# Layer 2's sums in a graph network: orders within a turn rewritten, activations two groups ahead, destination rows stored transposed

### What does this kernel compute?

```python
# layer 1: GraphConv, relu; then x = layernorm(x + out)
agg = segment_sum(h[src], dst) * rsqrt(deg_in)[:, None]
out = relu(agg @ weight + bias)
...
# layer 2; then x = layernorm(x + out)
h = elu(batchnorm_train(concat([x[row], edge_attr]) @ W1 + b1))
sums = segment_sum(h, col)
agg = sums / maximum(cnt, 1)[:, None]
z = concat([x, agg]) @ W2 + b2
out = elu(batchnorm_train(z))
```

### What was edited?

In `loop_f`:

- VectorE works on y and a of a group first, and only then on the Exp part (`f_low`) and, after the statistics, the ELU sum (`f_sum`) and the degree (`f_degree`) of the next group.
- ScalarE does Exp and Relu two groups ahead, at the turn's end, and the degree's root one group ahead.
- TensorE does the sums over edges first, then the transposes of the next rows, then (new) the transposes of the last turn's normalised rows (`f_back`), then the product of the next rows and the message product of the next group.
- SyncE loads table 0 of the next group once y is done, and table 1 once s is done, on a semaphore of its own; before, both loads waited for s. It stores the rows transposed, to `xdT_dram`, a turn late, and the plain store to `xd_dram` is gone. The rows of the group's boundary are read before the last of these stores.

In `loop_g` the rows are loaded transposed; the seven transposes, the copy out of PSUM and the store of the transposed rows are gone. `each_lagged` is `each_group` with a `first` argument.

```diff
--- before.py
+++ after.py
...
@@ -459,39 +468,51 @@
             for u in (0, 1):
                 sp.wait_ge(p1_x[u], 16 * (NG // 2 + 1))
             def d1_load(q):
-                wait(sp, d1["s"], d1["s"].prev(q))
                 sp.dma_start(XM[:, :, :], table_view(0, q, CW)).then_inc(d1_p, 16)
-                sp.dma_start(scratch(1), table_view(1, q, D)).then_inc(d1_p, 16)
-
-            def loop_f(q, i, u, more):
+
+            def d1_load1(q):
+                sp.dma_start(scratch(1), table_view(1, q, D)).then_inc(d1_q, 16)
+
+            def d1_store(q):
+                wait(sp, d1["T2c"], d1["T2c"].done(q))
+                sp.dma_start(xdT_dram[bass.ds(q, 1), :, :].rearrange("a p c -> p (a c)"), WK[:, 0, :]).then_inc(d1_st, 16)
+
+            def loop_f(q, i, u, first, more):
+                if more:
+                    wait(sp, d1["y"], d1["y"].done(q))
+                    d1_load(q + 1)
                 agg_store(2, q, i, u, D)
-                if more:
-                    d1_load(q + 1)
-                wait(sp, d1["x2"], d1["x2"].done(q))
-                sp.dma_start(xd_dram[bass.ds(q, 1), :, :].rearrange("a p c -> p (a c)"), WK[:, 3, :]).then_inc(d1_st, 16)
-
+                if not first:
+                    d1_store(q - 1)
+                if more:
+                    wait(sp, d1["s"], d1["s"].done(q))
+                    d1_load1(q + 1)
             d1_load(0)
-            each_group(sp, loop_f)
+            d1_load1(0)
+            each_lagged(sp, loop_f)
             boundary(2, D)
+            d1_store(EG - 1)
             sp.wait_ge(d1_st, 16 * EG)
-            sp.wait_ge(bd_sc, 48)
             def d2_load(q, u):
-                wait(sp, d2["T"], d2["T"].prev2(q))
-                sp.dma_start(WK[:, u, :], xd_dram[bass.ds(q, 1), :, :].rearrange("a p c -> p (a c)")).then_inc(d2_x[u], 16)
+                wait(sp, d2["zd"], d2["zd"].prev2(q))
+                sp.dma_start(flat(d2_xT(u)), xdT_dram[bass.ds(q, 1), :, :].rearrange("a p c -> p (a c)")).then_inc(d2_x[u], 16)
+
+            def d2_sums(q, u):
                 wait(sp, d2["zd"], d2["zd"].prev2(q))
                 sp.dma_start(scratch(3 + u), table_view(2, q, D)).then_inc(d2_p[u], 16)
             def loop_g(q, i, u, more):
                 if more:
                     d2_load(q + 1, 1 - u)
-                wait(sp, d2["aT"], d2["aT"].done(q))
-                sp.dma_start(xdT_dram[bass.ds(q, 1), :, :].rearrange("a p c -> p (a c)"), flat(d2_xT(u))).then_inc(d2_st[u], 16)
+                    d2_sums(q + 1, 1 - u)
                 wait(sp, d2["zc"], d2["zc"].done(q))
                 sp.dma_start(zdT_dram[bass.ds(q, 1), :, :].rearrange("a p c -> p (a c)"), flat(d2_zT(u))).then_inc(d2_st[u], 16)
             d2_load(0, 0)
+            sp.wait_ge(bd_sc, 48)
+            d2_sums(0, 0)
             each_group(sp, loop_g)
             def p2_load(q, u):
...
@@ -867,27 +887,31 @@
                     last = mm(pYt[:, k, :], elu_exp(u)[:, k, :], w2b[:, :], start=True, stop=True)
                 last.then_inc(h1["hw"].sem, 1)
-            def loop_f(q, i, u, more):
-                f_rows(q, u)
+            def f_back(q):
+                wait(pe, d1["x2"], d1["x2"].done(q))
+                for k in range(G):
+                    last = pe.transpose(pYt[:, k, :], scratch(3)[:, k, :], ident[:, :])
+                last.then_inc(d1["T2"].sem, 1)
+
+            def loop_f(q, i, u, first, more):
+                agg_rows(2, q)
                 if more:
                     d1_transpose(q + 1, i + u, 1 - u)
-                agg_rows(2, q)
+                if not first:
+                    f_back(q - 1)
                 if more:
                     d1_product(q + 1)
+                    wait(pe, d1["T2c"], d1["T2c"].prev(q))
+                    f_rows(q + 1, 1 - u)
             d1_transpose(0, 0, 0)
             d1_product(0)
-            each_group(pe, loop_f)
+            f_rows(0, 0)
+            each_lagged(pe, loop_f)
+            f_back(EG - 1)
             boundary(2, D)
             pe.wait_ge(bd_r, 3)
-            def g_transpose(q, h, u):
-                wait(pe, d2_x[u], h * 16 + 16)
-                wait(pe, d2["aT"], d2["aT"].prev(q))
-                for k in range(G):
-                    last = pe.transpose(pYt[:, k, :], scratch(u)[:, k, :], ident[:, :])
-                last.then_inc(d2["T"].sem, 1)
-
             def add_rows(to, rows_):
                 for k in range(G):
                     last = mm(to[:, k * P:(k + 1) * P], rows_(k), ident[:, :], start=False, stop=True, skip_group_check=True)
@@ -895,12 +919,11 @@
             def loop_g(q, i, u, more):
                 wait(pe, d2["sq"], d2["sq"].prev(q))
-                wait(pe, d2["aT"], d2["aT"].done(q))
+                wait(pe, d2_x[u], i * 16 + 16)
+                hold(pe)
                 columns(pX, ((w2a, flat(d2_xT(u))),), stop=False)
                 wait(pe, d2["sc"], d2["sc"].done(q))
                 add_rows(pX, lambda k: scratch(3 + u)[:, k, :]).then_inc(d2["zd"].sem, 1)
-                if more:
-                    g_transpose(q + 1, i + u, 1 - u)
                 wait(pe, s4["zc"], s4["zc"].prev(q))
                 hold(pe)
                 columns(pZ, ((w2a, flat(YS[:, span(q), :])),), stop=False)
@@ -908,7 +931,6 @@
                 add_rows(pZ, lambda k: GS[:, u, k, 0:D]).then_inc(s4["zs"].sem, 1)
-            g_transpose(0, 0, 0)
             each_group(pe, loop_g)
             gr.passed(pe)
@@ -1195,15 +1217,21 @@
                 hold(act)
                 A(out_, mid, ACT.Exp, scale=power).then_inc(st_e.sem, 1)
-            def elu_parts(st, q, u, bn, free=None):
+            def elu_low(st, q, u, bn, free=None):
                 if free:
                     wait(act, free, free.prev2(q))
                     hold(act)
                 A(elu_exp(u), Z[:, span(q), :], ACT.Exp, scale=bn[:, 0:1], bias=bn[:, 1:2]).then_inc(st["exp"].sem, 1)
+
+            def elu_top(st, q, u, bn, free=None):
                 if free:
                     wait(act, st["s1"], st["s1"].prev2(q))
                     hold(act)
                 A(elu_high(u), Z[:, span(q), :], ACT.Relu, scale=bn[:, 0:1], bias=bn[:, 1:2]).then_inc(st["v"].sem, 1)
+
+            def elu_parts(st, q, u, bn, free=None):
+                elu_low(st, q, u, bn, free)
+                elu_top(st, q, u, bn, free)
             def f_eq(q):
                 a = q + 2 * EG
@@ -1224,15 +1252,21 @@
                 hold(act)
                 A(scratch(2), pXt, ACT.Copy).then_inc(d1["aT"].sem, 1)
-            def loop_f(q, i, u, more):
-                f_messages(q)
+            def f_degree(q):
                 wait(act, d1["y"], d1["y"].prev(q))
                 wait(act, d1["a"], d1["a"].prev(q))
                 wait(act, d1["rc"], d1["rc"].done(q))
                 hold(act)
                 log_exp(NDD, NDD, RCD[:, span(q)], d1["nl"], d1["nd"], q, 0.5)
-                if more:
-                    elu_parts(h1, q + 1, 1 - u, bn1c, h1["hw"])
+
+            def f_back(q):
+                wait(act, d1_st, q * 16)
+                wait(act, d1["T2"], d1["T2"].done(q))
+                hold(act)
+                A(scratch(0), pYt, ACT.Copy).then_inc(d1["T2c"].sem, 1)
+
+            def loop_f(q, i, u, first, more):
+                f_messages(q)
                 wait(act, d1["y"], d1["y"].done(q))
                 hold(act)
                 square_sums(scratch(4), scratch(5), SS3, d1["sq"])
@@ -1240,46 +1274,49 @@
                 wait(act, d1["x1"], d1["x1"].prev(q))
                 hold(act)
                 log_exp(SD3, R3, SS3, d1["l3"], d1["r3"], q, -0.5, bias=eps_ln[:, 0:1], scale=1.0 / D)
-                if more:
+                agg_rows(2, q, i, u)
+                if more:
+                    f_eq(q + 1)
                     d1_copy(q + 1)
-                agg_rows(2, q, i, u)
-                if more:
-                    f_eq(q + 1)
+                if not first:
+                    f_back(q - 1)
                 wait(act, d1["x2"], d1["x2"].prev(q))
                 wait(act, d1["ag"], d1["ag"].done(q))
                 hold(act)
                 log_exp(SD2, R2, MVS[:, :, 1], d1["l2"], d1["r2"], q, -0.5, bias=eps_ln[:, 0:1], scale=1.0)
+                ahead = q not in (EG - 2, EG - 1) if isinstance(q, int) else True
+                if ahead:
+                    elu_low(h1, q + 2, u, bn1c, h1["hw"])
+                if more:
+                    f_degree(q + 1)
+                if ahead:
+                    elu_top(h1, q + 2, u, bn1c, h1["hw"])
             f_eq(0)
             elu_parts(h1, 0, 0, bn1c)
             d1_copy(0)
-            each_group(act, loop_f)
-
-            def g_copy(q, u, h):
-                wait(act, d2_st[u], h * 32)
-                wait(act, d2["zd"], d2["zd"].prev2(q))
-                wait(act, d2["T"], d2["T"].done(q))
-                A(d2_xT(u), pYt, ACT.Copy).then_inc(d2["aT"].sem, 1)
+            elu_parts(h1, 1, 1, bn1c)
```

(127 more changed lines are left out.)

### Where does the old version spend its time?

One profiled execution on the slowest core, in us unless ns is written; L12 is line 12 of the kernel. 1 busy time (PEld: TensorE's weight loads), 2 busy tenths in 40 slices (PEclk: granted clock), 3 DMA queues, 4 the chain that ended last, 5 costly groups with the idle time before them and its releaser, 6 DMA issues.

```text
span 2052.1 us, 33675 instructions
## 1 busy us (share of the span) xinstructions
PE 1349.8 (66%) x7732; PEld 1084.8 (53%) x7732; DVE 1237.7 (60%) x4754; ACT 1072.8 (52%) x4475; POOL 828.0 (40%) x856
## 2 busy tenths in 40 slices
PE   3775657674666636766555554766789999998430
PEld 2443546663566534554454443544677778787420
DVE  5664777773676638885666662222547677776760
ACT  1332445663666624554454541223777677777980
POOL 4774771003544234554433304554012333332676
PEclk9896677996678768887676766889899999999565
DMA  3112443444776536562434337998127745545221
GB/s 81 46 46 85 146 135 105 130 136 103 106 120 110 124 72 140 121 133 81 131 101 134 107 100 142 171 170 165 63 89 262 262 149 156 153 151 152 84 87 39
DMA packets 224280, 250.60 MB, mean 122 GB/s; under 512 B 21353, under 2 KB 178166, under 8 KB 224234
## 3 DMA queue, kind: packets, MB, share of 16 engines
q1 hardware_dynamic: 202154, 212.28, 33.0%
q0 software_dynamic: 22080, 37.82, 15.7%
HBM read 145.88 MB, written 105.40 MB: 122 GB/s over the span
## 4 chain that ended last, share of the span: by engine, by line
PE 25%; DVE 10%; issue 8%; ACT 7%; DMA 7%; POOL 6%; DVEq 0%; ACTq 0%; POOLq 0%; SPq 0%
DMA GS<-sums,IX 5%; POOL out L665 3%; PE pX L946 3%; PE pZ L946 3%; POOL GS L572 3%; PE acc L938 2%; PE pY L938 2%; PE pY L867 2%; DVE WK L1660 2%; ACT WK L1286 1%; ACT WK L1018 1%; PE pZ L823 1%; PE pX L947 1%; PE pZ L947 1%; DMA WK<-sums 1%
## 5 line engine op out<-in xcount | busy, mean ns | idle before, releaser
L572 POOL DMA_INDIRECT GS<-sums,IX x294 | 286.9, 976 | 117.4 <-issue 85.8
L572 POOL DMA_INDIRECT GS<-in_x,IX x196 | 193.2, 986 | 75.9 <-issue 52.5
L742 PE MATMUL acc<-XM 128*128 128x129 f32 x784 | 130.1, 332 | 133.7 <-DVE XM L1562 133.7
L640 POOL TENSOR_TENSOR GS<-WK,pn 128x896 f32<-128x896 f32 x56 | 113.6, 2029 | 235.3 <-ACT pn L1333 235.3
L742 PEld LDWEIGHTS acc<-XM 128*128 128x128 f32 x784 | 118.7, 238 | 148.6 <-DVE XM L1562 148.6
L1018 ACT ACTIVATE WK<-WK 128x128 f32<-128x128 f32 x490 | 144.0, 295 | 48.1 <-DVE WK L1544 43.6
L1018 ACT ACTIVATE WK<-pX 128x128 f32<-128x128 f32 x350 | 91.0, 291 | 88.9 <-PE pX L736 54.4
L736 PEld LDWEIGHTS pX<-wM,WK 128*128 128x128 f32 x700 | 113.2, 253 | 25.8 <-issue 25.8
L736 PE MATMUL pX<-wM,WK 128*128 128x128 f32 x700 | 124.9, 349 | 0.0
L665 POOL DMA_INDIRECT out<-YS,OUTI x98 | 103.6, 1057 | 50.6 <-issue 28.3
L602 POOL DMA_INDIRECT sums<-LR,REPI x4 | 4.0, 1007 | 287.3 <-issue 172.0
(11 more groups left out here) (362 smaller groups left out, 4100.8 us busy)
## 6 DMA issues: line engine op xcount, KB each, us to landing
WK<-x_dram SPq DMA_DIRECT2D x60, 448.0 KB, 4.0
WK<-in_xT SPq DMA_DIRECT2D x58, 448.0 KB
x_dram<-WK SPq DMA_DIRECT2D x56, 448.0 KB, 5.3
out<-GS SPq DMA_DIRECT2D x56, 448.0 KB, 3.2
sums<-PT SPq DMA_DIRECT2D x42, 448.0 KB, 3.4
WK<-sums SPq DMA_DIRECT2D x28, 448.0 KB, 6.7
sums<-PT SPq DMA_DIRECT2D x14, 462.0 KB, 4.2
XM<-sums SPq DMA_DIRECT2D x14, 462.0 KB, 5.0
```

Source lines behind the costliest of these rows:

```text
L572: pool.indirect_dma_start(GS[:, u, k, 0:width], None, rows_of, bass.IndirectOffsetOnAxis(ap=IX[:, u, k:k + 1], axis=0)).then_inc(gathered[ ...
L640: pool.tensor_tensor(GS[:, u, :, 0:D], scratch(10 + u), pn[:, u, 4, :].unsqueeze(2).broadcast_to([P, G, D]), ALU.mult)\
L742: last = mm(acc[:, 0, 0:D + 1], XM[:, k, 0:D], XM[:, k, 0:D + 1], start=False, stop=False, skip_group_check=True)
```

### What were the times without the change?

| | |
|---|---|
| time, median of 3 runs | 2056.48 us (2054.91 to 2057.22) |
| the profiled execution: time, span | 2053.78 us, 2052.1 us |
| granted TensorE clock, mean | 0.805 |
| busy of the span | TensorE 66%, VectorE 60%, weight load 53%, ScalarE 52%, GpSimd 40% |
| DMA | 250.60 MB, mean 122 GB/s |
| `loop_f`, 14 turns | 963 to 1240 us |
| `loop_g`, 14 turns | about 1248 to 1434 us |

### What was expected?

The prediction took a ring of hand-overs to bound the first loop, where no engine is full, and DMA transfers the second. Savings of 54, 25 and 3 us sum to 82 us, giving 1975 us, range 1945 to 2012.

### What happened to the run time?

The kernel now needs 4.5% less time.

The changed kernel takes 1964.39 us (median of 4 runs, 1962.08 to 1972.34) against 2056.85 us for the kernel before, timed beside it: a ratio of 0.9547, 95% interval 0.9522 to 0.9572, or 92 us less. The forecast was 82 us less (1975 us, range 1945 to 2012).

The account below looks back on a forecast made before the run.

Parts of the forecast that it names:

- The ring: Layer 2's destination-row loop: hand-overs of 19.47 us a turn lose 8.6, gain 1.9 of y and 0.5 of hand-overs: 13.3 us.
- The turn: Layer 2's destination-row loop: 15.6 us a turn after the change, 14 x 3.9 = 54 us saved.
- TensorE's order: First loop: TensorE needs 10.6 us a turn plus seven new transposes, estimated at 2 us, in an order with waits.
- the late second load: First loop: the second load of a turn starts late, behind two stores; one reason for taking 15.6 us a turn.
- the allowance of 2.3 us: First loop: what the forecast turn of 15.6 us holds above 13.3 us, for TensorE's work and a load behind two stores.
- The second loop: Next loop: transfers limit at 178 GB/s; four 459 kB pieces for five, 10.3 us for 12.9; 25 of 36 us counted.
- The boundary: Between the loops: the rows at the group's boundary are read before the last store instead of behind it, 3 us saved.
- The way to a slower kernel: First loop: loads queue behind stores, a turn near 29 us in the bad case; chance of a slower kernel 0.04.
- The 2090 us: Whole kernel: forecast time if half of the first loop's turns took near 29 us, with loads queued behind stores.
- The sum: Whole kernel: 54 us from the first loop, 25 from the next and 3 at the group's boundary, 82 us saved.

### Why was the prediction right, and where its terms were off?

**The main cause.** Most of the 92 us come from the order of work in the first loop. A turn there was set by a ring of hand-overs, the closed chain of steps from one use of an engine to the same use a turn later. The new orders took the message product and the ELU steps off that ring: 19.6 us a turn became 13.7, 76 us over 13 turns, with nearly the same work on VectorE (12.5 us of busy time a turn before, 12.2 after). Before, VectorE waited 4.1 us a turn in front of y for a root that ScalarE did behind the message copy; after, it waited there in the first turn alone. For the second normalisation's root and the load of the sums it waited 1.4 us a turn before and 0.1 after. (The part of the loads, which are now issued earlier, was tested by no run of its own; VectorE had waited 0.4 us a turn for them.) With the new orders alone, the plain store and the old second loop, the kernel's time was 0.9589 of that of the kernel before; with the whole change it is 0.9547, and the difference is 9 us with an uncertainty of 7. So about nine tenths of the gain are the orders.

**The ring, right in kind.** The prediction took 8.6 us (from the end of one normalisation to the squares of the next rows) off the ring and put 1.9 us of y and 0.5 us of hand-overs in their place. Putting only VectorE's Exp correction and ELU sum back at the start of the turn, with the same operations on every engine, made the turn 17.0 us and cost 43 us: VectorE then waited 3.6 us a turn for the first normalisation's root, behind y, instead of 0.9. Up to 1 of these 3.3 us a turn can be TensorE's lower clock in that run (0.70 for 0.86), at which the message product took 3.3 us a turn for 2.3. Putting only ScalarE's Exp and Relu back to one group ahead cost 10 us with an uncertainty of 8, 1.0 a turn by the trace. So VectorE's place for the ELU mattered some three times as much a turn as the second group of lead.

**The turn, mis-sized.** The prediction gave 13.3 us for the ring and then 15.6 for the turn, for TensorE's order and the late second load. The turn was 13.7. The failed step is the allowance of 2.3 us: it priced other rings and a late load though no row showed them longer than the 13.3 us; what was over the ring measured 0.4 us. The loop saved 76 us and not 54. What bounds it is VectorE, busy 12.2 us a turn and waiting 0.9 for the first root: one more VectorE operation of 1.1 us lengthened the turn by 1.3 us. The seven transposes together with the higher TensorE clock of the changed kernel (0.86) left the turn as it is without them at 0.75, 13.7 us in both. The load that starts late was no limit: in this loop the two stores and the two loads of a turn landed in 3.0 to 5.1 us each in the median, and VectorE never waited in front of the operations that read it.

**TensorE's clock.** In this loop of the changed kernel one shape of matmul, the 128x128 product of the gathered rows, takes 275 ns at the least and 421 in the median. The granted clock rose from 0.70 before (677 matmuls in 264 us) to 0.86 after (755 in 178 us). The Trainium skill, "TensorE: Matmul & The Clock Gate", section "What's actually happening", names two levels, 1.2 and 2.4 GHz, and activity as what releases the higher one; the rise with the denser turn agrees, and both values lie between the half and the full clock. Busy time by itself doesn't show it: with the new orders alone TensorE was busy 125 of 178 us at 0.75, more than the changed kernel's 116 at 0.86, since its matmuls took longer. The rise gave no time that shows: the turn was 13.7 us at 0.75 as at 0.86. What it gives from 0.70 to 0.75 no run shows.

**The second loop, mis-sized the other way.** The prediction read 0.95 of the DMA engines at 178 GB/s as a limit in bytes, so that four pieces in place of five are worth up to 36 us, and counted 25. Measured: 11 us (184 to 173), with a DMA share that stayed at 0.90 while the rate fell from 175 to 146 GB/s. The failed step is one price for all bytes. By queue, the gather took 55% of the engines' time before and 58% after, for a fifth and a quarter of the bytes. A plain transfer of 459 kB takes 3.0 x 0.459 = 1.4 us of all engines, one turn's gather 15.4 x 0.459 = 7.1 us. So the removed transfer was worth 1.4 us a turn, 19 us if the engines were the only limit. Measured were 11. An argument for the rest, which no run tests: the chain of waits of a turn goes through the issue of seven gathers on GpSimd (0.95 us each, 0.30 between) and then some 9 to 11 us until the last one lands (8.97 in a turn of the changed kernel, 11.20 in one before), and a removed plain transfer shortens that only in part. On another chip the second loop took 179.5 us in its old form and 167.3 and 168.1 in the changed one, 11 to 12 us there too. The gather is dear for what it reads: reading distinct rows in its place, its share fell to 17% and the kernel took 30 us less. The Trainium skill, "DMA: Bandwidth & Descriptors", section "Rules for kernel authors", lets the source of a transfer repeat (a broadcast); it gives no price for it, and here the list of repeated rows was 4.4 times as dear a megabyte (15.4 against 3.5 us).

**The boundary, right.** The rows at the group's boundary were read before the last store: the step from the last normalisation to their product fell from 3.9 to 1.8 us, 2 us and not 3. What is left of the step are the transposes of the last group (1.76 us), which now stand there.

**The way to a slower kernel** (the prediction's rival: loads queued behind stores, 29 us a turn) did not come: the slow load that it leaned on was one of the second loop, where the gather filled the engines. In the first loop the gather took 12.5% of them. The 2090 us given for it don't follow from the prediction's own terms either: seven turns of 29 us in place of 15.6 add 94 us to 1975, which is 2069.

**The sum.** 54 + 25 + 3 = 82 us was forecast, and 79.5 (with the boundary's 2) + 11 = 90.5 us is what the two profiles show. Two errors, 22 us too little in the first loop and 14 too much in the second, covered one another in part. To that extent it is luck that the total came within 10 us; the mechanism, a shorter ring, was right.

### What carries over to other kernels?

In a loop whose engines hand work to each other and none is full, write the ring down: every step between two uses of the same engine. Steps that depend only on earlier data can stand in an engine's list where it waits for another engine; here that was worth 5.9 of 19.6 us a turn with nearly the same operations. Once one engine's busy time comes near the turn (158 of 178 us here) further orders can bring little, and less work on that engine is what counts. Before pricing a saved transfer by the rate in GB/s, read the busy share of each queue: a stretch at 94% can be filled for the larger part by a gather that moves a fifth of the bytes.

### What did the runs show of the hardware?

A gather of 512-byte rows whose list names mostly one row took 15.4 us of all 16 DMA engines for a megabyte, a gather of as many distinct rows 3.5 us, and plain transfers about 3 us in both. The same list read from another table earlier in the kernel before took 13.3 us a megabyte (39.7% of 180 us for 5.37 MB, 520 to 700 us), so it is the list and not the loop. Engines that look 90% busy can be held by which rows are read and not by bytes. Whether it is the one repeated row or the order of the others is open. In the first loop, where the gather reads other rows (those of x at the destinations), 2.65 MB took 12.5% of 80 us, or 3.8 us a megabyte (changed kernel, 1050 to 1130 us), so it isn't the gather as such.
